# Two feed-forward layers around a gated scan on one core: the routing chain one work item sooner, the last tile's output columns two items later

## The chip, the cores and the metric

The kernel runs on one core of one Trainium2 chip. The metric is the device time of one launch in microseconds (us). Before the change the median of three runs is 1924.82 us (1924.46 to 1926.60). Engines are named as the profile names them: PE is TensorE (PEld its weight loads), DVE VectorE, ACT ScalarE, POOL GpSimd, SP the engine that here issues most DMAs.

## The reference, cut to what matters

Input x is 8 x 512 tokens of 256 values (4096 tokens). Three layers follow each other:

```python
x = x + 0.5 * ffn(layernorm(x))
x = x + attn(layernorm(x))
x = x + 0.5 * ffn(layernorm(x))

def ffn(x):                       # D=256, hidden 512, 8 experts, top 2, one shared expert
    shared_out = (silu(x @ sw1) * (x @ sw3)) @ sw2
    logits = x @ router_w.T + experts_bias
    rw, sel = top_k(logits, 2);  rw = softmax(rw)
    moe_out = sum over the two chosen experts e of rw_e * (silu(x @ w1[e]) * (x @ w3[e])) @ w2[e]
    return moe_out + shared_out

def attn(x):                      # 16 heads of 16
    h = rmsnorm(x) * norm_w;  v = h @ W_v.T
    gates = softmax((h @ W_a.T).reshape(..., 16, 16, 17));  a0, A = gates[..., 0], gates[..., 1:]
    state[t] = A[t] @ state[t-1] + a0[t] * v[t]        # a scan over 512 steps
    return x + state @ W_out.T
```

## The kernel before, in words

Products are made of float16 halves: a value is split into a high and a low part, and a product is three matmuls (high x high, high x low, low x high). The program has three blocks one after the other, with a barrier between them: `ffn` for the first layer ("block 1" below), `attention`, and `ffn` again ("block 2").

**An ffn block.** Its work is cut into items of 256 tokens. The 16 *shared* items use the shared expert. The 39 *sparse* items hold the (token, expert) pairs sorted by expert. 12 shared items come first in block 1 and 8 in block 2 (`early`), then the sparse ones, then the other shared ones. While the first shared items run, the *routing chain* works out which token goes to which sparse item. An item n on PE (`item`, L569) is: `up` of half 0 (L546, 24 matmuls), the transposes of the next item's rows (L472, 8), `down` of half 0 of item n-1 (L561, 12), `up` of half 1 (24), `down` of half 1 of item n-1 (12). For each half ACT makes the silu (`half`, L741), DVE multiplies (L972, semaphore `hid_ok`), ACT makes the high part (L748), DVE the low part (L978, `h_lo`). The `up` of a half waits for the `hid_ok` of two halves before; `down` waits for `h_lo`. DVE also adds a shared item's result to x (`add_y`, L985).

**The routing chain.** On DVE, in this order: `best_logits` (L869, L872), `best_experts` (L877, L879), `members` (L882 to L887); PE: `ranks` (L509, L510), which waits for `members`; DVE: `counts` (L901 to L911), `slots` (L915 to L921), `tiles` (L926 to L929), `shares` (L892 to L895), `places` (L934 to L937), then four times `one_hots` (L945, L947), each followed on PE by `tokens_of_slots` (L517, semaphore `inv_ok`); last `decode` (L954 to L965), which releases the gathers of token rows on POOL's queue (L1073) and, in block 1, SP's loads of the weights of the last two experts. Every engine runs its instructions in the order written, so where a step stands between the halves of an item sets what it delays:

```python
            item(0, 0, None, (best_logits, best_experts))
            item(1, 1, 0, (members, None))
            item(2, 0, 1, (shares, counts))
            item(3, 1, 2, (slots, tiles))
            places()
```

The first function of a pair runs between the two halves of the item, the second behind it.

**Weights in block 1.** 24 parts of expert weights are scaled and rounded by ACT (L54, L59; two parts an item, between the halves) and their low parts made by POOL (`part_low`, L65, the parts numbered i). POOL stops ahead of one part until all four `tokens_of_slots` are done. The last six parts (the two experts whose weights SP loads late, two buffers) run behind POOL's first four gathers. The first sparse item waits on PE for all 24.

**The end of attention (the drain).** The last two tiles' output is copied, transposed and multiplied while the normalised rows for block 2's router are already made: for each n of 16, PE does `products(n)` (L214) and `rows_turned(n + 2)` (L204); ACT `columns(n)` (L229) and `row(n + 2)` (L246, up to n + 2 = 7 also L240); POOL (n below 8) or DVE the low part (L259). Between them stand, for the last tile, PE `out_transpose` (L1353) and `out_product` (L1304), ACT `out_columns` (L1486, L1489) and `output` (L1495), POOL the low part (L1585) and the addition to x (L1592, `x_add`). DVE takes the last tile's statistics (L287) at n = 12 behind `x_add`; ACT then takes the root (L222) and DVE goes on. `by_act` is 8.

Of the kernel before, what the change touches and what calls it, by code (L numbers as in the profile page):

```python
# [369 lines left out]
def ffn(nc, g, tag, a, out):  # L370
# [5 lines left out]
    with ExitStack() as ctx:  # L376
# [89 lines left out]
        def _(pe):  # L466
# [115 lines left out]
            if first:  # L582
                pe.wait_ge(loading.split_lo, n_shared)
            item(0, 0, ws, None, lambda: shared_rows(1, 1), nothing)
            item(1, 1, ws, ws, lambda: shared_rows(2, 2), nothing)
            ranks()
            item(2, 0, ws, ws, lambda: shared_rows(3, 3), nothing)
            for n in range(3, 7):
                item(n, n % 2, ws, ws, lambda: shared_rows(n + 1, n + 1), lambda: pe.wait_ge(y_sh, n - 2))
                if n >= 5:  # L590
                    tokens_of_slots(2 * (n - 5))
                    tokens_of_slots(2 * (n - 5) + 1)
            if early > 8:
                with pe.Fori(0, (early - 8) // 2) as q:
                    m, n = 2 * q + 7, 2 * q + 8
# [32 lines left out]
            with pe.Fori(0, (SPARSE - 5) // 2) as q:  # L628
                n = 2 * q + 3
# [178 lines left out]
        def _(dve):  # L808
# [114 lines left out]
            def tiles():  # L923

                passed3 = passed.rearrange("p (n e) -> p n e", e=NE)
                then(dve.tensor_tensor(passed3, g.iota[:, NE + SHARED:].unsqueeze(2).broadcast_to((P, SPARSE, NE)),  # L926
                                       tend.unsqueeze(1).broadcast_to((P, SPARSE, NE)), ALU.is_ge))
                then(dve.tensor_reduce(prod[:, 0:SPARSE], passed3, AX.X, ALU.add))
                then(dve.tensor_scalar(g.texp, prod[:, 0:SPARSE], NE - 1.0, None, ALU.min))  # L929

            def places():


                then(dve.tensor_scalar(slot_a, slot_f, 1.0 / P, 0.5 - 0.5 / P, ALU.mult, ALU.subtract))  # L934
                then(dve.tensor_scalar(slot_a, slot_a, 12582912.0, None, ALU.add))
                then(dve.tensor_scalar(slot_a, slot_a, 12582912.0, None, ALU.subtract))
                then(dve.scalar_tensor_tensor(out=slot_b, in0=slot_a, scalar=-float(P), in1=slot_f, op0=ALU.mult, op1=ALU.add))  # L937
                dve.engine_nop().then_inc(slots_ok, 1)

            def one_hots(c):  # L940
                if c >= 2:
# [56 lines left out]
                if extra[1]:  # L998
                    extra[1]()

            item(0, 0, None, (best_logits, best_experts))
            item(1, 1, 0, (members, None))
            item(2, 0, 1, (shares, counts))
            item(3, 1, 2, (slots, tiles))
            places()
            item(4, 0, 3, (lambda: one_hots(0), lambda: one_hots(1)))
            item(5, 1, 4, (None, lambda: one_hots(2)))
            item(6, 0, 5, (lambda: one_hots(3), decode))
            item(7, 1, 6)
            if early > 8:  # L1010
                with dve.Fori(4, early // 2) as q:
# [41 lines left out]
        def _(pool):  # L1053
# [5 lines left out]
            if first:  # L1059
# [1 line left out]
                for n in range(n_shared):  # L1061
                    loading.shared_low(pool, n)
                for i in range(n_whole * n_shared):
                    if i == 9:
                        pool.wait_ge(inv_ok, PAIRS // CHUNK)
                    part_low(i)

# [86 lines left out]
def attention(nc, g, a):  # L1154
    with ExitStack() as ctx:
# [137 lines left out]
        def _(pe):  # L1293
# [118 lines left out]
            for n in range(SHARED):  # L1412
# [3 lines left out]
                if n == 1:  # L1416
                    pe.wait_ge(ot_full, last - LAG_A + 1)
                    out_product(last, product_slot(last - LAG_A))
                if n == by_act - 1:
                    pe.wait_ge(o_sb, last - LAG_A + 1)  # L1420
                    out_transpose(last, turned_slot(last - LAG_O))
                if n == by_act:
                    pe.wait_ge(ot_full, last - LAG_A + 2)
                    out_product(last + 1, product_slot(last + 1 - LAG_A))

        @block.scalar
        def _(act):
# [102 lines left out]
            for n in range(SHARED):  # L1530
# [7 lines left out]
                    out_columns(k, turned_slot(k))  # L1538
                if n == 3:
                    output(k, product_slot(k))  # L1540
                if n == by_act - 1:
                    out_columns(k + 1, turned_slot(k + 1))
                if n == by_act:
                    output(k + 1, product_slot(k + 1))

        @block.gpsimd
# [283 lines left out]
```

## Time and profile before

| what | value |
|---|---|
| median of 3 runs | 1924.82 us |
| the profiled execution: its own time | 1926.45 us |
| the profiled execution: span, first to last instruction | 1924.4 us |
| mean granted TensorE clock | 0.947 |
| block 1's first twelve shared items on PE | 69 to 201 us |
| the drain of attention | 1370 to 1419 us |
| block 2's first eight shared items on PE | 1421 to 1515 us |

The span and what lies around it make up the execution's own time: 2.05 us lie outside the span. The engines' shares of busy time are means over very different stages. For this change three stretches matter, the last three rows of the table. In the lists of waits, a row says who waited for whom, how long in total, how often, and the longest.

### The profile page before, as it was taken

The numbers are of one execution on the slowest core, as the hardware profiler recorded it, in microseconds if no ns is written. First come the engines' busy times: TensorE is split into PE (matmuls) and PEld (weight loads), VectorE is DVE, ScalarE is ACT, GpSimd is POOL, SyncE is SP. The second block draws the span as 40 slices with busy tenths as digits, with TensorE's granted clock in tenths as the row PEclk, the third lists the DMA queues.
The fourth block names the chain that finished last, engine by engine and source line by source line (L and its number), as shares of the span: only waits on it lengthen the run. The fifth ranks groups of instructions, "written<-read, shape, count | busy, mean of one in ns | idle before, by whom it ended". The sixth has DMA issues, their size and how long they took to land. (4 is left out here: it accounts for less than half of the span.)

```text
span 1924.4 us, 42825 instructions
## 1 busy us (share of the span) xinstructions
PE 1625.3 (84%) x14384; PEld 1268.6 (66%) x14385; DVE 1277.3 (66%) x3983; ACT 853.0 (44%) x1592; POOL 907.9 (47%) x1253
## 2 busy tenths in 40 slices
PE   2788799999993788888888888887369899999996
PEld 2576699998972445555555555554258699989995
DVE  6687333333359389999999999999957433333356
ACT  3765444444433434444444444443544344444442
POOL 1325344444412467777777777777300244444410
PEclk9998899999995899999999999999569899999998
DMA  9601222222236388999989999899352121221236
GB/s 181 225 1 36 81 98 93 95 95 88 87 100 196 86 222 228 234 225 228 218 228 232 231 225 225 221 232 230 70 184 102 34 64 62 65 65 62 57 103 178
DMA packets 208505, 273.65 MB, mean 142 GB/s; under 512 B 78896, under 2 KB 185904, under 8 KB 204016
## 3 DMA queue, kind: packets, MB, share of 16 engines
q1 hardware_dynamic: 191744, 226.00, 44.8%
q0 software_dynamic: 16624, 45.91, 7.7%
q8 instruction: 76, 1.25, 0.3%
q14 instruction: 61, 0.50, 0.1%
HBM read 149.70 MB, written 122.16 MB: 141 GB/s over the span
## 5 line engine op out<-in xcount | busy, mean ns | idle before, releaser
L546 PE MATMUL psum<-work,expert_weights 128*128 128x256 f16 x5280 | 629.1, 277 | 21.9 <-POOL expert_weights L65 9.8
L546 PEld LDWEIGHTS psum<-work,expert_weights 128*128 (+1 forms) x5280 | 523.2, 99 | 92.9 <-issue 14.4
L1304 PE MATMUL psum<-gate_weights,work 128*128 128x272 f16 (+1 forms) x3840 | 481.6, 270 | 7.0 <-POOL work L1585 3.7
L972 DVE SCALAR_TENSOR_TENSOR work<-work,psum 128x512 f32<-128x512 f32 x220 | 151.0, 686 | 377.7 <-ACT work L741 377.3
L1304 PEld LDWEIGHTS psum<-gate_weights,work 128*128 128x128 f16 x3840 | 314.7, 98 | 120.7 <-issue 62.8
L1073 POOL DMA_INDIRECT work<-token_rows,tokens_of_slots x156 | 152.8, 979 | 386.0 <-PE psum L472 256.7
L561 PE MATMUL psum<-expert_weights,work 128*128 (+1 forms) x2640 | 325.2, 273 | 2.1 <-DVE work L978 2.1
L741 ACT ACTIVATE work<-psum 128x512 f32<-128x512 f32 x220 | 130.8, 595 | 352.9 <-PE psum L546 352.3
L978 DVE TENSOR_TENSOR work<-work 128x512 f16<-128x512 f32 x220 | 163.8, 744 | 168.8 <-ACT work L748 168.8
L561 PEld LDWEIGHTS psum<-expert_weights,work 128*128 128x128 f16 x2640 | 253.4, 98 | 31.5 <-issue 1.8
L1469 ACT ACTIVATE expert_weights<-psum 128x544 f32<-128x544 f32 x256 | 159.5, 623 | 202.4 <-PE psum L1337 202.4
L1656 DVE TENSOR_REDUCE work<-psum 128x16 bf16<-128x272 f32 x512 | 220.3, 430 | 28.0 <-PE psum L1304 28.0
L1720 DVE TENSOR_REDUCE psum<-expert_weights 128x16 f32<-128x272 f32 x512 | 227.2, 444 | 16.7
L1563 POOL TENSOR_TENSOR work<-expert_weights 128x512 f32<-128x512 f32 x128 | 169.3, 1323 | 101.9 <-ACT expert_weights L1469 101.9
L748 ACT ACTIVATE work<-work 128x512 f16<-128x512 f32 x220 | 138.5, 629 | 170.6 <-DVE work L972 170.5
L1715 DVE TENSOR_TENSOR expert_weights<-expert_weights,psum 128x256 f32<-128x256 f32 x512 | 209.4, 409 | 4.4 <-DMA expert_weights<-gates 4.4
L1080 POOL DMA_INDIRECT expert_outputs<-gate_weights,places_of_slots x156 | 154.8, 992 | 96.2 <-ACT gate_weights L769 51.6
L1566 POOL TENSOR_TENSOR work<-work 128x256 f32<-128x256 f32 (+2 forms) x384 | 183.3, 477 | 30.1
L1474 ACT ACTIVATE work<-psum 32x128 bf16<-32x128 bf16 x256 | 67.6, 264 | 197.8 <-PE psum L1331 197.7
L1331 PE MATMUL psum<-work 128*32 128x128 bf16 x256 | 58.8, 230 | 92.1 <-DVE work L1656 92.1
L1331 PEld LDWEIGHTS psum<-work 128*32 128x32 bf16 x256 | 23.7, 92 | 164.3 <-DVE work L1656 161.6
L1679 DVE RECIPROCAL expert_weights<-expert_weights 128x16 f32<-128x16 f32 x512 | 124.2, 243 | 0.0
(179 smaller groups left out, 1495.6 us busy)
## 6 DMA issues: line engine op xcount, KB each, us to landing
gates<-expert_weights SPq DMA_DIRECT2D x128, 576.0 KB, 6.5
expert_weights<-gates SPq DMA_DIRECT2D x128, 576.0 KB, 7.4
work<-expert_outputs SPq DMA_DIRECT2D x64, 256.0 KB, 3.3
expert_weights<-in_w SPq DMA_DIRECT2D x18, 512.0 KB, 10.5
split_weights<-expert_weights SPq DMA_DIRECT2D x18, 512.0 KB, 2.7
expert_weights<-split_weights SPq DMA_DIRECT2D x1, 9216.0 KB, 36.7
token_rows<-gate_weights SPq DMA_DIRECT2D x2, 4096.0 KB, 14.6
expert_weights<-in_W_a POOLq DMA_DIRECT2D x17, 256.0 KB, 4.5
```

Of the source, the lines that this page charges most:

```text
L546: last = pe.matmul(ps[:, h, c * ITEM:(c + 1) * ITEM], g.wf[:, bass.ds(wbase + off, P)], xt[par][:, lx, k], start=(i == 0), stop=(i == 5))
L561: last = pe.matmul(yp[:, par, s * D:(s + 1) * D], hb[2 * par + h][:, lh, c, s * P:(s + 1) * P], g.wf[:, bass.ds(wbase + off, D)], start=(h ...
L978: dve.tensor_tensor(hb[2 * par + h][:, 1].rearrange("p c t -> p (c t)"), hid[h], hb[2 * par + h][:, 0].rearrange("p c t -> p (c t)"), ALU. ...
L1073: pool.indirect_dma_start(rows[n % 2][:, s * D:(s + 1) * D], None, g.xn_dram, bass.IndirectOffsetOnAxis(ap=g.tok[:, c:c + 1], axis=0)).the ...
L1080: pool.indirect_dma_start(g.outs, bass.IndirectOffsetOnAxis(ap=g.place[:, c:c + 1], axis=0), yst[n % 2][:, s * D:(s + 1) * D], None).then_ ...
L1304: last = pe.matmul(out, left[:, l, k], right[r][:, k], start=(i == 0), stop=(i == 5))
L1469: act.activation(gate[par][:, 2 * j:2 * j + 2, 0:GATE], lp[r][:, :, 0:GATE], ACT.Exp, scale=1.0 / WS).then_inc(ex_ok, 1)
L1563: pool.tensor_tensor(t4, e[:, :, :, 1:9], e[:, :, :, 9:17], ALU.add).then_inc(tr, 1)
L1566: pool.tensor_tensor(tree[:, :, 0:wd], tree[:, :, 0:wd], tree[:, :, wd:2 * wd], ALU.add).then_inc(tr, 1)
L1656: dve.tensor_reduce(mx[r][:, h % 2 * M:h % 2 * M + M], lp[r][:, h % 2, 0:GATE].rearrange("p (i j) -> p i j", j=M + 1), AX.X, ALU.max).then ...
L1715: dve.tensor_tensor(rows[:, :, 1:], rows[:, :, 1:], prev.unsqueeze(1).broadcast_to((P, M, M)), ALU.mult).then_inc(sc, 1)
L1720: dve.tensor_reduce(dots, rows, AX.X, ALU.add).then_inc(sc, 1)
```

## The change

It moves work on PE, DVE, ACT and POOL in the two ffn blocks and in the drain, and changes no instruction's shape.

```diff
@@ PE, ffn
             item(0, 0, ws, None, lambda: shared_rows(1, 1), nothing)
+            ranks()
             item(1, 1, ws, ws, lambda: shared_rows(2, 2), nothing)
-            ranks()
             item(2, 0, ws, ws, lambda: shared_rows(3, 3), nothing)
             for n in range(3, 7):
                 item(n, n % 2, ws, ws, lambda: shared_rows(n + 1, n + 1), lambda: pe.wait_ge(y_sh, n - 2))
-                if n >= 5:
-                    tokens_of_slots(2 * (n - 5))
-                    tokens_of_slots(2 * (n - 5) + 1)
+                if n in (4, 5):
+                    tokens_of_slots(2 * (n - 4))
+                    tokens_of_slots(2 * (n - 4) + 1)
@@ DVE, ffn: the release of slots_ok moves from the end of places() to the end of tiles()
-            item(0, 0, None, (best_logits, best_experts))
-            item(1, 1, 0, (members, None))
-            item(2, 0, 1, (shares, counts))
-            item(3, 1, 2, (slots, tiles))
+            best_logits()
+            best_experts()
+            members()
+            item(0, 0, None)
+            item(1, 1, 0, (counts, slots))
             places()
-            item(4, 0, 3, (lambda: one_hots(0), lambda: one_hots(1)))
-            item(5, 1, 4, (None, lambda: one_hots(2)))
-            item(6, 0, 5, (lambda: one_hots(3), decode))
+            item(2, 0, 1, (tiles, shares))
+            item(3, 1, 2, (lambda: one_hots(0), lambda: one_hots(1)))
+            item(4, 0, 3, (None, lambda: one_hots(2)))
+            item(5, 1, 4, (lambda: one_hots(3), decode))
+            item(6, 0, 5)
             item(7, 1, 6)
@@ POOL, block 1
                 for i in range(n_whole * n_shared):
-                    if i == 9:
+                    if i == 7:
                         pool.wait_ge(inv_ok, PAIRS // CHUNK)
                     part_low(i)
@@ PE, the drain
-                if n == by_act - 1:
+                if n == by_act + 1:
                     pe.wait_ge(o_sb, last - LAG_A + 1)
                     out_transpose(last, turned_slot(last - LAG_O))
-                if n == by_act:
+                if n == by_act + 2:
                     pe.wait_ge(ot_full, last - LAG_A + 2)
                     out_product(last + 1, product_slot(last + 1 - LAG_A))
@@ ACT, the drain
-                if n == by_act - 1:
+                if n == by_act + 1:
                     out_columns(k + 1, turned_slot(k + 1))
-                if n == by_act:
+                if n == by_act + 3:
                     output(k + 1, product_slot(k + 1))
```

DVE at the start of block 1's shared items, before (L972 and L978 are the two DVE steps of one half of an item, L869 to L887 are `best_logits`, `best_experts` and `members`, L985 is `add_y`):

```order
L972 SCALAR_TENSOR_TENSOR work<-work,psum 128x512
L978 TENSOR_TENSOR work<-work 128x512
L869 SCALAR_TENSOR_TENSOR work<-psum,router_bias 128x256
L872 MAX work<-work 128x8 x32
L972 SCALAR_TENSOR_TENSOR work<-work,psum 128x512
L978 TENSOR_TENSOR work<-work 128x512
L877 MAX_INDEX gate_weights<-work 128x8 x32
L879 TENSOR_TENSOR gate_weights<-work 128x32
L972 SCALAR_TENSOR_TENSOR work<-work,psum 128x512
L978 TENSOR_TENSOR work<-work 128x512
L882 CAST gate_weights<-gate_weights 128x64
L885 TENSOR_TENSOR work<-iota,gate_weights 128x256 x2
```

The three steps are spread over one and a half items. The same place on DVE now:

```order
L869 SCALAR_TENSOR_TENSOR work<-psum,router_bias 128x256
L872 MAX work<-work 128x8 x32
L877 MAX_INDEX gate_weights<-work 128x8 x32
L879 TENSOR_TENSOR gate_weights<-work 128x32
L882 CAST gate_weights<-gate_weights 128x64
L885 TENSOR_TENSOR work<-iota,gate_weights 128x256 x2
L887 TENSOR_TENSOR gate_weights<-work 128x256
L972 SCALAR_TENSOR_TENSOR work<-work,psum 128x512
L978 TENSOR_TENSOR work<-work 128x512
```

All three steps stand ahead of the first half of item 0.

PE at the same place, before (L546 is `up`, L561 `down`, L472 the transposes of rows, L509 and L510 `ranks`):

```order
L472 MATMUL psum<-identity,gate_weights 128x128 x8
L546 MATMUL psum<-work,expert_weights 128x256 x48
L472 MATMUL psum<-identity,gate_weights 128x128 x8
L561 MATMUL psum<-expert_weights,work 128x256 x12
L546 MATMUL psum<-work,expert_weights 128x256 x24
L561 MATMUL psum<-expert_weights,work 128x256 x12
L509 MATMUL psum<-gate_weights,before 128x256
L510 MATMUL psum<-gate_weights,ones 128x256
```

`ranks` stands behind item 1. PE at this place now:

```order
L472 MATMUL psum<-identity,gate_weights 128x128 x8
L546 MATMUL psum<-work,expert_weights 128x256 x24
L509 MATMUL psum<-gate_weights,before 128x256
L510 MATMUL psum<-gate_weights,ones 128x256
L546 MATMUL psum<-work,expert_weights 128x256 x24
```

`ranks` has moved between items 0 and 1.

ACT in the drain, before, from `row(9)` (L229 is `columns`, L246 `row`, L1486 and L1489 `out_columns`, L1495 `output`, L222 the root for the last four tiles):

```order
L246 ACTIVATE gate_weights<-work 128x2x256
L1486 ACTIVATE work<-psum 128x256
L1489 ACTIVATE work<-psum 128x256
L229 ACTIVATE work<-psum 128x1024
L246 ACTIVATE gate_weights<-work 128x2x256
L1495 ACTIVATE work<-psum 128x256
L229 ACTIVATE work<-psum 128x1024
```

The two copies stand behind `row(9)` and the output behind `row(10)`. ACT in the drain now, from `row(11)` on (the line numbers of the copies are 3 higher in the changed file):

```order
L246 ACTIVATE gate_weights<-work 128x2x256
L1489 ACTIVATE work<-psum 128x256
L1492 ACTIVATE work<-psum 128x256
L229 ACTIVATE work<-psum 128x1024
L246 ACTIVATE gate_weights<-work 128x2x256
L229 ACTIVATE work<-psum 128x1024
L246 ACTIVATE gate_weights<-work 128x2x256
L1498 ACTIVATE work<-psum 128x256
L229 ACTIVATE work<-psum 128x1024
L222 ACTIVATE std<-mean_var,eps 128x4
```

The copies moved two steps on, the output three, and it is now the last but one ahead of the root.

## Rows read from the trace of the kernel before

**Rows 1.** The page: busy us (share of the span) xinstructions of each engine.

```profile
PE 1625.3 (84%) x14384; PEld 1268.6 (66%) x14385; DVE 1277.3 (66%) x3983; ACT 853.0 (44%) x1592; POOL 907.9 (47%) x1253
```

**Rows 2.** PE's waits, 1421 to 1515 us (block 2): us in total, times, longest.

```profile
PE psum L517 <- DVE gate_weights L947: 9.0, 3, 6.2
PE psum L509 <- DVE gate_weights L887: 4.3, 1, 4.3
PE psum L472 <- DMA work<-token_rows,tokens_of_slots: 2.2, 1, 2.2
PE psum L546 <- DVE work L972: 1.6, 1, 1.6
```

**Rows 3.** PE's waits, 68.9 to 212 us (block 1); L509's reads as in rows 2.

```profile
PE psum L546 <- POOL expert_weights L65: 9.8, 1, 9.8
PE psum L517 <- DVE gate_weights L947: 9.6, 3, 6.2
PE psum L546 <- DVE work L972: 8.1, 4, 2.6
```

**Rows 4.** Timeline of DVE, block 2: start, us, line, operation, count [idle before].

```profile
1429.70 2.27 DVE L872 MAX8 work<-work 128x8 f32<-128x8 f32 x32
...
1440.83 0.88 DVE L885 TENSOR_TENSOR work<-iota,gate_weights 128x256 f32<-128x256 f32 x2
...
1469.56 3.65 DVE L945 TENSOR_SCALAR work<-lanes,gate_weights,token_numbers 128x128 f16<-128x128 f16 x16
1473.12 1.45 DVE L947 TENSOR_TENSOR gate_weights<-lanes,gate_weights 128x1248 f16<-128x1248 f16 x1
```

**Rows 5.** Chain of waits in order of time: start, us, what (`best_experts` of block 2).

```profile
1434.08 4.37 DVE gate_weights L877 x33
```

**Rows 6.** Timeline of PE, block 2: half 0 of items 2, 6, 7, 8 and 9.

```profile
1442.46 4.45 PE L546 MATMUL psum<-work,expert_weights 128*128 128x256 f16 x24
...
1482.91 2.78 PE L546 MATMUL psum<-work,expert_weights 128*128 128x256 f16 x24
...
1499.90 5.09 PE L546 MATMUL psum<-work,expert_weights 128*128 128x256 f16 x24
...
1514.59 2.78 PE L546 MATMUL psum<-work,expert_weights 128*128 128x256 f16 x24
...
1522.90 2.78 PE L546 MATMUL psum<-work,expert_weights 128*128 128x256 f16 x24
```

**Rows 7.** Stretches: us, busy (x) of PE, PEld, DVE, ACT, POOL, clock, DMA.

```profile
1442.20:1446.70 4.50, 4.47 (x26) 3.30 (x27) 1.87 (x3) 2.14 (x3) 0.00 (x0) 0.62 0.94 405
```

**Rows 8.** Timeline of PE, block 1: items 5, 6 and the first sparse one.

```profile
130.13 2.79 PE L546 MATMUL psum<-work,expert_weights 128*128 128x256 f16 x24 [2.52 <-DVE work L972]
...
137.73 2.78 PE L546 MATMUL psum<-work,expert_weights 128*128 128x256 f16 x24
...
211.30 3.95 PE L546 MATMUL psum<-work,expert_weights 128*128 128x256 f16 x21 [9.85 <-POOL expert_weights L65]
```

**Rows 9.** Timeline of DVE, block 1.

```profile
101.91 2.21 DVE L978 TENSOR_TENSOR work<-work 128x512 f16<-128x512 f32 x1 [0.70 <-ACT work L748]
...
111.69 1.78 DVE L920 TENSOR_TENSOR gate_weights<-work,gate_weights 128x256 f32<-128x256 f32 x1
```

**Rows 10.** Timeline of POOL, block 1.

```profile
101.44 2.14 POOL L65 TENSOR_TENSOR expert_weights<-expert_weights 128x1024 f16<-128x1024 f32 x1 [5.97 <-ACT expert_weights L59]
...
182.92 1.33 POOL L1073 DMA_INDIRECT work<-token_rows,tokens_of_slots  x1 [0.15 <-issue]
```

**Rows 11.** Timeline of ACT, the drain.

```profile
1398.90 0.38 ACT L1486 ACTIVATE work<-psum 128x256 f16<-128x256 f32 x1 [2.28 <-PE psum L1353]
...
1404.12 0.38 ACT L1495 ACTIVATE work<-psum 128x256 f32<-128x256 f32 x1 [3.13 <-PE psum L1304]
...
1410.14 0.29 ACT L222 ACTIVATE std<-mean_var,eps 128x4 f32<-128x4 f32 x1
```

**Rows 12.** Timeline of DVE, the drain: the last tile's statistics.

```profile
1408.01 0.42 DVE L287 BATCH_NORM_STATS2 stats<-x_tokens 128x6 f32<-128x256 f32 x1
```

More of the change, by code:

```diff
@@ L929, in tiles @@
                 then(dve.tensor_scalar(g.texp, prod[:, 0:SPARSE], NE - 1.0, None, ALU.min))
+                dve.engine_nop().then_inc(slots_ok, 1)
             def places():
@@ L937, in places @@
                 then(dve.scalar_tensor_tensor(out=slot_b, in0=slot_a, scalar=-float(P), in1=slot_f, op0=ALU.mult, op1=ALU.add))
-                dve.engine_nop().then_inc(slots_ok, 1)
             def one_hots(c):
```

## The prediction

> **What bounds the kernel now.** I read the page first. PE is busy 84% of the span and DVE 66% [rows 1], but these are means: the sparse items run back to back on PE, the gated scan in the middle does not, and the change touches neither. It touches three stretches, so I took the list of PE's waits for each, and behind it the timelines.
>
> In block 2 PE waits four times for the routing chain [rows 2]: 4.3 us for `members` ahead of `ranks`, 9.0 us in three waits for one-hots, 1.6 us for a DVE half that stands behind a one-hot, and 2.2 us for the first gathered rows. The reader is to see that every one of them ends with the routing chain or with an item's DVE half queued behind it: DVE decides here, PE follows. A full item without waits takes 8.31 us (1522.90 - 1514.59, [rows 6]). Block 1 shows the same list, with more waits behind DVE halves (8.1 us in four) [rows 3], and at its end a wait of 9.85 us for POOL's last low part of the weights [rows 8]. In the drain ACT stands still 2.28 us ahead of the two copies and 3.13 us ahead of the output [rows 11].
>
> Time is saved where a wait goes. A wait that stays the same relative to the items costs what it cost before. Since the number of items doesn't change, the rule for the sum is: how much sooner does the same point of the chain come, less one item.
>
> **Block 2, the cleanest case (POOL computes nothing here).** `members` can start when the router's last product is done, about 1419.2, since DVE is idle then. It takes some 0.45 for the logits, 2.27 + 0.04 for the 32 maxima, 4.4 for the indices, 0.2, and 1.5 for `members` [rows 4, 5]: ready at 1428.1. PE finishes `up` of both halves of item 0 at about 1429.5, so `ranks` no longer waits: 4.3 us go. The price is that the first DVE half of item 0 runs at 1428.1 instead of 1427.2. What is queued behind it is ACT's high part, DVE's low part and PE's `up` of item 1, which is at 1429.8 at the earliest: covered with 1 us to spare. Were the cover gone, it would cost 0.9.
>
> After the wait for `ranks`, 24 matmuls took 4.45 instead of 2.78 us; the granted clock of that stretch is 0.62, so part of it lay at 1.2 GHz rather than 2.4 [rows 6, 7]. Without the idle time that goes too: 1.7 us.
>
> Next, the 1.6 us behind the first one-hots. DVE now has `counts`, `slots` and `places` in item 1, `tiles` and `shares` in item 2. Adding the steps up (a half 0.7 + 0.7 with ACT's 0.7 between, `add_y` 0.6, `counts` 2.4, `slots` 3.4, `places` 1.0, `tiles` 1.3, `shares` 1.0, one-hots 3.65 + 1.45 less overlap, about 5.0 [rows 4]), DVE finishes half 1 of item 3 at 1459.4. PE, without the wait at item 2, is at item 2 at 1438.1 and reaches half 1 of item 4 at 1438.1 + 2 x 8.31 + 4.4 = 1459.1. The wait falls from 1.6 to about 0.3 us; I take 1.4 us as gained. The wait for the second one-hots (2.3 us) stays, so item 5 starts at 1467.2, where before item 6 started at 1482.91 [rows 6]: 15.7 sooner, less 8.3, is 7.4.
>
> From there items 4 and 5 now are items 5 and 6 before, to the wait of 6.2 us for the last one-hots included. Then comes the difference. Before, item 7 followed with the gather still on its way: 1499.90 to 1514.59, 14.7 us for an item of 8.3 [rows 6]. Now item 6 follows, which needs no gathered rows. It still starts at the low clock (5.09 instead of 2.78, 2.3 us more), 10.6 us, and item 7, at the high one, takes 8.3 with its rows landed some 5 us ahead. 14.7 - 10.6 is 4.1 us gained. Block 2 in all: 4.3 + 1.7 + 1.4 + 4.1 = 11.5 us.
>
> **Block 1.** The same moves, but here ACT also splits weights, and POOL's low parts stand in DVE's way. The trace shows it: the DVE step L978 that began at 101.91, half a microsecond into a low part on POOL (101.44 for 2.14), took 2.21 where others take 0.7, and a product in `slots` took 1.78, where the same step in block 2 took 0.43 [rows 9, 10]. Steps of DVE that read PSUM, as L972, kept their 0.7 beside low parts.
>
> Walking block 1 with these steps and no collision but the one on the first one-hots (which takes 6.8 before and after, as one low part falls on it in both), DVE is done with half 1 of item 3 at 112.0, against 130.1 for half 1 of item 4 before [rows 8]: 18.1 sooner, less one item of 8.3, is 9.8. That is the upper bound. Low parts 3, 4 and 5 now fall on `slots`, on a low step of item 2 and on `shares`, at 1.35 + 1.5 + 1.3 by the two rows just quoted (the third is an estimate between them). That gives 116.1 and 5.7 us. The lower bound: were each of the six low parts of items 0 to 2 to cost its full 2.14 instead of the 4.15 together, 8.7 more, no more than half of it on the path, 1.4 us would be left. I take 5.7, since it is built from collisions that this trace shows.
>
> Does the end of block 1 follow? PE waits there for POOL, not for DVE [rows 8]. POOL's queue is: low parts up to the hold, the hold until the last `inv_ok`, the parts behind it, four gathers from 182.92 [rows 10], then the last six parts with SP's loads between. The hold moves from part 9 to part 7, that is by one item's two parts, and so does its release: five parts are waiting at the release before and after. ACT's part 12 waits for POOL's part 8, which is now the second behind the release, about 4.4 us after it, while ACT is held by `decode` for longer: covered. SP's loads of the late weights are released by `decode`, 18 us sooner, and have landed anyway. So this chain hangs on ACT's item 9, which comes with the items: the wait of 9.85 stays and the whole end moves by 5.7.
>
> A rule on this belongs here. The Trainium skill, "SBUF — State Buffer", section "SBUF: two separate sides", says that VectorE and GpSimd share one port pair as an exclusive lock, held for a whole instruction, and that whichever starts first blocks the other. The DVE row of 2.21 us beside the low part agrees. By that rule POOL could also be the one that waits, which would lengthen the split chain; in this trace the low parts keep to 2.1 us, so I give this nothing.
>
> **The drain.** The copies move from n = 7 to n = 9, the output from n = 8 to 11. The 2.28 us ahead of the copies are not a late transfer: PE's transpose stands behind `rows_turned`, which waits for the low part of the row that ACT has just made. At n = 9 the order is the same, so the same 2.3 us come back. The output now stands behind one more `columns` and `row`, so of the 3.13 about 1.5 stay. But `x_add` of the last tile comes later: by the same steps at 1408.5, while DVE took the last statistics at 1408.01 [rows 12]. DVE now waits there. What follows is the root on ACT: before it began at 1410.14, after ACT's own backlog [rows 11]; now it begins when DVE's variances are out, 1408.5 + 0.4 + 0.4 = 1409.35. I take 0.8 us gained. Bounds: 3.1 if the whole wait of the output went, 2 us lost if `x_add` came a further 2.8 us later, behind one more of POOL's or ACT's steps.
>
> **The sum.** 11.5 + 5.7 + 0.8 = 18.0 us against the profiled execution of 1926.45, that is 1908.4. The profiled execution is 1.6 above the median of the runs, so against 1924.82 it is 1906.8.
>
> **The rivals.**
> - Block 1 gains in full. For it: ACT's rounding of parts shifts with the items, so the low parts may miss DVE's steps. Against it: DVE is nearly always at work there now. 9.8 instead of 5.7: 1902.7.
> - Block 1 gains almost nothing, since collisions or ACT's exp and its two table loads (which now meet item 2 without the wait for `ranks` to hide in) take it: 1.4 instead of 5.7, and a first one-hot wait in block 2 that stays: 1924.8 - 10.1 - 1.4 - 0.8 = 1912.5.
> - The change doesn't do what it says: the chain's work on DVE merely moves ahead, PE waits at other places, and only the gather wait and the one for `ranks` in block 2 go, 2.2 + 4.3: 1918.3. Against it: DVE was idle for over 10 us at the start of both blocks, and the moved work fills that time.
> - Slower: the clock. PE now meets more short waits in items 3 to 5 of block 1. If they held the granted clock at the lower level there, three items would cost up to 8.3 us more each, 25 in all, and in block 1 the DVE-bound time hides less than 6 of it; with the other gains of 18 the time would be 1924.8 - 18 + 19 = 1925.8, and with the same in one item of block 2 (8.3 more) 1934. It decides from three items at the lower level on. Against it: the waits of 2.5 us in items 4 and 5 before left the next `up` at 2.79 [rows 8]. On this the Trainium skill's "TensorE: Matmul & The Clock Gate", section "Part 1", says that throttled is the default state and activity releases it; the 0.62 behind the 4.3 us wait [rows 7] agrees.
>
> **How the numbers follow.** The forecast 60%, block 1 in full 17%, block 1 almost nothing 15%, chain merely moved 5%, slower or about even by the clock 3%. The predicted time is the forecast's, 1906.8. The range reaches to both neighbours, 1901.5 to 1913.5; it leaves out the last two cases and little more. What a measurement can tell here is about 0.2%, 3.9 us: faster than 1920.9 are the first four cases nearly in full, 95%; the same 3%; slower 2%.
>
> **What would show each step right or wrong.** In the changed profile PE's waits for `members` (L509) are gone in both blocks, and the 24 matmuls behind `ranks` take 2.8 us; the one-hot waits keep some 9 to 10 us a block. Block 2's eight shared items last about 81.5 us instead of 93.1 (1421.5 to 1514.6), with no wait for gathered rows. The twelve of block 1 last some 5.7 us less, with DVE steps of over 1.5 us in `slots` and `shares`, and the wait for POOL stays near 9.9. In the drain ACT again waits about 2.3 ahead of the copies, and DVE waits for `x_add`. The prediction is wrong if block 1's end doesn't follow its items, if a new wait of PE for ACT's silu or row copies (L733, L741) of over 3 us shows in items 2 to 4, or if `up` keeps taking 5 us there.

## The result, and the profile after

The changed kernel takes 1908.89 us (median of 4 runs, 1906.32 to 1909.65) against 1925.39 for the kernel before on the same chip: a ratio of 0.9912, 95% interval 0.9894 to 0.9929, or 16.5 us. Forecast were 18.0 us, and a time of 1906.8 with a range of 1901.5 to 1913.5.

The page's line of busy time, beside [rows 1]: the engines do the same work, with the same counts on each.

```profile
PE 1622.4 (85%) x14384; PEld 1270.2 (67%) x14385; DVE 1279.8 (67%) x3983; ACT 853.6 (45%) x1592; POOL 907.9 (48%) x1253
```

PE's waits of the changed kernel in block 2 (1414 to 1500 us; us in total, times, longest), beside [rows 2]:

```profile
PE psum L517 <- DVE gate_weights L947: 9.0, 3, 6.2
PE psum L546 <- ACT work L733: 1.1, 1, 1.1
...
PE psum L546 <- DVE work L972: 0.2, 1, 0.2
```

The waits for `members` (L509) and for the gathered rows are gone, that for a DVE half is 0.2 instead of 1.6, and the one for one-hots is what it was. The timeline of PE there, the two items whose starts carry the sum:

```profile
1478.16 1.22 PE L517 MATMUL psum<-gate_weights,work 128*128 128x78 f16 x16 [6.24 <-DVE gate_weights L947]
1479.18 3.96 PE L546 MATMUL psum<-work,expert_weights 128*128 128x256 f16 x24
...
1488.66 2.78 PE L546 MATMUL psum<-work,expert_weights 128*128 128x256 f16 x24
1491.28 0.61 PE L472 MATMUL psum<-identity,work 128*128 128x128 f16 x8
...
1496.97 2.78 PE L546 MATMUL psum<-work,expert_weights 128*128 128x256 f16 x24
```

Item 6 (1479.18) follows the last one-hots, item 7 (1488.66) needs no wait, and item 8, the first sparse one, starts at 1496.97. The block began at 1417.31, so up to there it lasts 79.7 us, where it lasted 93.1 [rows 6].

PE's waits in block 1 (66 to 205 us), beside [rows 3]:

```profile
PE psum L546 <- DVE work L972: 10.8, 4, 4.7
PE psum L517 <- DVE gate_weights L947: 7.0, 2, 6.2
```

Less is left of the one-hot waits, more of those behind DVE halves: 17.8 us in the two lines together, as before (17.7). The gain of this block is the wait for `members` (L509), gone from the list. The timeline of PE shows half 1 of item 4 and half 0 of items 5 and 7 (before: [rows 8]), and the first sparse item:

```profile
117.11 5.30 PE L546 MATMUL psum<-work,expert_weights 128*128 128x256 f16 x24 [3.95 <-DVE work L972]
...
125.13 2.78 PE L546 MATMUL psum<-work,expert_weights 128*128 128x256 f16 x24
...
155.00 2.79 PE L546 MATMUL psum<-work,expert_weights 128*128 128x256 f16 x24 [1.91 <-DVE work L972]
...
206.01 5.30 PE L546 MATMUL psum<-work,expert_weights 128*128 128x256 f16 x24 [9.31 <-issue]
```

The timeline of DVE in the same stretch names what it met (POOL's low parts 0 to 6 began at 79.91, 82.46, 86.76, 92.61, 101.62, 104.52 and 111.36, each 2.12 to 2.14 us long):

```profile
80.38 2.21 DVE L978 TENSOR_TENSOR work<-work 128x512 f16<-128x512 f32 x1 [0.77 <-ACT work L748]
...
86.81 0.29 DVE L909 TENSOR_REDUCE gate_weights<-work 128x8 f32<-128x128 f32 x1
87.13 1.79 DVE L910 TENSOR_TENSOR_SCAN gate_weights<-gate_weights 128x8 f32<-128x8 f32 x1
...
92.82 2.19 DVE L917 SCALAR_TENSOR_TENSOR gate_weights<-gate_weights 128x256 f32<-128x256 f32 x1
...
102.44 1.86 DVE L978 TENSOR_TENSOR work<-work 128x512 f16<-128x512 f32 x1 [0.70 <-ACT work L748]
...
104.82 1.87 DVE L892 TENSOR_SCALAR gate_weights<-gate_weights 128x32 f32<-128x32 f32 x1
...
109.55 5.55 DVE L945 TENSOR_SCALAR work<-lanes,gate_weights,token_numbers 128x128 f16<-128x128 f16 x16
```

The drain, ACT's timeline, beside [rows 11]: the wait ahead of the copies is the same 2.28 us, that ahead of the output is 1.70 instead of 3.13, and the root begins at 1405.90.

```profile
1398.58 0.38 ACT L1489 ACTIVATE work<-psum 128x256 f16<-128x256 f32 x1 [2.28 <-PE psum L1356]
...
1403.81 0.38 ACT L1498 ACTIVATE work<-psum 128x256 f32<-128x256 f32 x1 [1.70 <-PE psum L1307]
...
1405.90 0.30 ACT L222 ACTIVATE std<-mean_var,eps 128x4 f32<-128x4 f32 x1 [0.80 <-DVE mean_var L265]
```

And DVE's, beside [rows 12], which now waits for the last tile's sum:

```profile
1405.03 0.43 DVE L287 BATCH_NORM_STATS2 stats<-x_tokens 128x6 f32<-128x256 f32 x1 [3.63 <-POOL x_tokens L1595]
```

For the comparisons below, three stretches are read off PE's timeline of each profile: block 1 from its first `up` to the first sparse item, block 2 from its first `up` to item 8, and the drain from the first `row` transposes (L204) to block 2's first `up`.

| profile | block 1 | drain | block 2 |
|---|---|---|---|
| before | 142.4 | 47.5 | 93.1 |
| changed | 136.8 | 47.0 | 79.7 |
| changed, again (e10) | 137.9 | 47.0 | 81.8 |
| e1, block 2 alone | 141.8 | 47.5 | 81.1 |
| e2, block 1 alone | 138.4 | 47.5 | 93.8 |
| e3, drain alone | 140.9 | 47.0 | 94.3 |
| e4, parts that read nothing | 132.6 | 47.0 | 81.5 |
| e5, hold at 6 | 137.9 | 47.0 | 81.4 |
| e6, hold at 9 | 137.2 | 47.0 | 81.8 |
| e7, gathers sooner | 133.8 | 47.0 | 81.6 |
| e8, drain's order | 136.6 | 44.7 | 80.0 |
| e9, both of e7, e8 | 133.8 | 44.7 | 81.0 |

The same code varies by 1.5 us from profile to profile in block 1 (before, e1, e3) and by 2.1 in block 2; the drain repeats to 0.1. A single pair of profiles is therefore good to about 2 us in each block: the first pair alone gives 5.5 us for block 1, the averages 4.2. The long stretch between block 1 and the drain, which no run changes, lies between 1162.5 and 1165.7 us.

### The profile page after: what moved, and what is told of

It reads as the page before. It is cut to its first block and busy times, and to the rows that moved or that the text cites. A ratio compares the mean times of both kernels' runs of the same rounds, so it can differ in the third digit from the quotient of the medians.

```text
span 1907.1 us, 42823 instructions
## 1 busy us (share of the span) xinstructions
PE 1622.4 (85%) x14384; PEld 1270.2 (67%) x14385; DVE 1279.8 (67%) x3983; ACT 853.6 (45%) x1592; POOL 907.9 (48%) x1253
## 5 line engine op out<-in xcount | busy, mean ns | idle before, releaser
L546 PE MATMUL psum<-work,expert_weights 128*128 128x256 f16 x5280 | 625.1, 276 | 22.8 <-DVE work L972 11.0
L546 PEld LDWEIGHTS psum<-work,expert_weights 128*128 (+1 forms) x5280 | 521.9, 99 | 90.9 <-issue 16.9
L972 DVE SCALAR_TENSOR_TENSOR work<-work,psum 128x512 f32<-128x512 f32 x220 | 150.9, 686 | 353.3 <-ACT work L741 352.9
L561 PE MATMUL psum<-expert_weights,work 128*128 (+1 forms) x2640 | 324.6, 273 | 1.6 <-DVE work L978 1.6
L978 DVE TENSOR_TENSOR work<-work 128x512 f16<-128x512 f32 x220 | 164.5, 748 | 166.9 <-ACT work L748 166.9
L561 PEld LDWEIGHTS psum<-expert_weights,work 128*128 128x128 f16 x2640 | 253.8, 98 | 30.3 <-DVE work L978 1.4
L748 ACT ACTIVATE work<-work 128x512 f16<-128x512 f32 x220 | 138.4, 629 | 158.9 <-DVE work L972 158.8
```

The lines of the kernel that those rows point to most:

```text
L546: last = pe.matmul(ps[:, h, c * ITEM:(c + 1) * ITEM], g.wf[:, bass.ds(wbase + off, P)], xt[par][:, lx, k], start=(i == 0), stop=(i == 5))
L561: last = pe.matmul(yp[:, par, s * D:(s + 1) * D], hb[2 * par + h][:, lh, c, s * P:(s + 1) * P], g.wf[:, bass.ds(wbase + off, D)], start=(h ...
L748: act.activation(hb[2 * par + h][:, 0].rearrange("p c t -> p (c t)"), hid[h], ACT.Copy).then_inc(h_hi, 1)
L972: dve.scalar_tensor_tensor(out=hid[h], in0=hid[h], scalar=AS / WS, in1=up_[:, h], op0=ALU.mult, op1=ALU.mult).then_inc(hid_ok, 1)
L978: dve.tensor_tensor(hb[2 * par + h][:, 1].rearrange("p c t -> p (c t)"), hid[h], hb[2 * par + h][:, 0].rearrange("p c t -> p (c t)"), ALU. ...
```

## The experiments

**e1, block 2 alone.** In block 2 the new order of DVE's steps, `ranks` and the slots' products one item sooner; block 1 and the drain as before.

```
-            item(0, 0, None, (best_logits, best_experts))
-            item(1, 1, 0, (members, None))
+            if not first:          # the new order; else the old one
+                best_logits(); best_experts(); members()
+                item(0, 0, None)
+                item(1, 1, 0, (counts, slots))
```

> The kernel before with the routing chain and ranks moved in block 2 alone. My theory: the gain of block 2 stands by itself. 11.5 us were forecast, 13.4 us were seen between block 2's first up and its first sparse item, of which about 2 us are a shorter stretch at the lower granted clock (4.16 instead of 5.01 us, 3.96 instead of 5.09 us for 24 matmuls). So 11.5 to 13.5 us faster than before, some 1912.5; block 2's eight shared items last 79.5 to 82 us. Rival (part of the gain comes from elsewhere, or needs the drain): under 9 us.

Measured: 1911.86 us (5 runs) against 1924.18, ratio 0.9940, interval 0.9926 to 0.9953: 11.5 us less (9.0 to 14.2). PE's waits in block 2 (in e1 and e2 the lines are numbered 5 higher: L952 is L947, L977 is L972):

```profile
PE psum L517 <- DVE gate_weights L952: 7.6, 2, 5.3
PE psum L546 <- ACT work L738: 1.1, 1, 1.1
```

The block is worth its term, and it needs nothing of the other two parts; the rival, under 9 us, lies at the interval's edge.

**e2, block 1 alone**, with the hold at part 7: the same edit under `if first`.

> The kernel before with the routing chain, ranks and POOL's hold moved in block 1 alone. My theory: 5.3 to 5.7 us, since the three low parts that fall on slots, a low step of item 2 and shares take 4 of the 9.8 us; the first sparse item starts at about 206 us instead of 211.3. Then about 1919.7. Rival (in the timed runs most of block 1's gain is given back in the stretch behind it, where the changed kernel's profile was 1.7 us longer): 2 to 4 us faster, 1921 to 1923.

Measured: 1922.26 us (11 runs), ratio 0.9989, interval 0.9980 to 0.9998: 2.1 us less, 0.4 to 3.8. Its PE waits in block 1:

```profile
PE psum L546 <- DVE work L977: 10.8, 3, 4.3
...
PE psum L517 <- DVE gate_weights L952: 7.4, 2, 6.2
```

The stretch itself is 2.5 to 4 us shorter than the three profiles with the old block 1; the runs say no more than 3.8. The 5.3 to 5.7 that I expected are outside, and the time is in the rival's range of 2 to 4 us. The rival's reason isn't borne out: from the first sparse item to the drain e2's profile takes 1162.5 us, the kernel before 1162.8, so nothing is given back there.

**e3, the drain alone**: the copies at n = 9 and the output at n = 11, both blocks as before.

```
-                if n == by_act - 1:     # ACT: copies
+                if n == by_act + 1:
-                if n == by_act:         # ACT: output
+                if n == by_act + 3:
```

> The kernel before with only the drain's copies and output moved. My theory: 0.6 to 0.8 us faster, within what can be measured; in the profile ACT waits 2.3 us ahead of the copies again, 1.7 ahead of the output, and DVE now waits 3.6 us for x_add. Rival (the output's wait of 3.1 us was all on the path): 3 us faster.

Measured: 1925.14 us (11 runs), ratio 1.0002, interval 0.9993 to 1.0011. Nothing that can be measured; the stretch is 0.5 us shorter in the trace. The wait ahead of the copies is there in this kernel too:

```profile
1403.56 0.38 ACT L1486 ACTIVATE work<-psum 128x256 f16<-128x256 f32 x1 [2.28 <-PE psum L1353]
```

**e4, low parts that read nothing.** Block 1's low parts 0 to 5 become memsets on POOL, so that POOL works at the same places without reading; the low halves of those weights are left zero. On part 6, which falls on the first one-hots, nothing is changed.

```
+                if i < 6:
+                    c_ = e * WEXP + ALL_PARTS[n] + PART
+                    pool.memset(g.wf[:, c_:c_ + PART], 0.0).then_inc(split_lo, 1)
+                    return
```

> The changed kernel, with POOL's low parts 0 to 5 of block 1 replaced by memsets of the same 1024 columns (the low halves of two experts' weights are left out as zero), so that POOL reads nothing from SBUF there. My theory (collisions with low parts cost 4.1 us of block 1): DVE's steps L978, L910, L917, L892 take their usual 0.2 to 0.7 us, PE's first wait for DVE's L972 falls from 4.7 to under 1.5 us, block 1's shared items end 3.5 to 4.5 us sooner and so does the launch, 1904.8. Rival (DVE's slow steps are not on the path, ACT's exp and table loads set item 3's start): under 1 us, since the PE wait then ends with ACT.

Measured: 1904.85 us (4 runs), ratio 0.9891, interval 0.9876 to 0.9906, the time that was expected, though the interval overlaps that of the changed kernel. DVE's timeline, the six rows of the steps that were longer in the changed kernel:

```profile
80.27 0.69 DVE L978 TENSOR_TENSOR work<-work 128x512 f16<-128x512 f32 x1 [0.77 <-ACT work L748]
...
86.90 0.17 DVE L910 TENSOR_TENSOR_SCAN gate_weights<-gate_weights 128x8 f32<-128x8 f32 x1
...
90.99 0.42 DVE L917 SCALAR_TENSOR_TENSOR gate_weights<-gate_weights 128x256 f32<-128x256 f32 x1
...
98.86 0.69 DVE L978 TENSOR_TENSOR work<-work 128x512 f16<-128x512 f32 x1 [0.70 <-ACT work L748]
100.07 0.17 DVE L892 TENSOR_SCALAR gate_weights<-gate_weights 128x32 f32<-128x32 f32 x1
...
103.44 5.55 DVE L945 TENSOR_SCALAR work<-lanes,gate_weights,token_numbers 128x128 f16<-128x128 f16 x16
```

Five steps are back at their clean length, 7.8 us less in all (1.52, 1.62, 1.77, 1.17 and 1.70), and the one-hots under part 6, which still reads, keep their 5.55. The memsets are shorter than the low parts as well (0.95 us). The steps at 80.27, 86.90 and 90.99 began inside one, so for them it is the kind of POOL's work that counts; L892 at 100.07 met none. POOL's timeline has the first memset, which ran beside the step at 80.27 and cost it nothing:

```profile
79.77 0.95 POOL L1062 MEMSET expert_weights<- 128x1024 f16 x1 [19.60 <-ACT expert_weights L59]
```

What it is worth for the items, from PE's timeline of this kernel (half 1 of item 4, half 0 of items 5 and 7):

```profile
111.02 4.46 PE L546 MATMUL psum<-work,expert_weights 128*128 128x256 f16 x24 [3.04 <-DVE work L972]
...
118.62 2.78 PE L546 MATMUL psum<-work,expert_weights 128*128 128x256 f16 x24
...
148.92 4.46 PE L546 MATMUL psum<-work,expert_weights 128*128 128x256 f16 x24 [2.81 <-DVE work L972]
```

Half 1 of item 4 comes 6.1 us sooner (111.02 for 117.11), item 5 6.5, the first sparse item 4.4 (201.66 for 206.01): the matmuls of item 7 took 4.46 instead of 2.79 behind a wait of 2.81 instead of 1.91. So the collisions cost 6.1 us on DVE's way to item 4 and some 4 at the end of the block.

**e5 and e6, the hold's place.** The low parts pause for the one-hots ahead of part 6 instead of 7, and ahead of part 9 as before the change.

```
-                    if i == 7:
+                    if i == 6:          # e5;  e6: if i == 9:
```

> The changed kernel with POOL's hold ahead of part 6 instead of 7, so that no low part falls on the first one-hots. By the collision theory the one-hots L945 take 3.65 instead of 5.55 us, the wait at half 1 of item 4 falls by 1.9 us; against it a sixth low part now stands behind the release, beside decode, which gets about 1 us longer at most. Net 1 to 2 us faster than the changed kernel, 1907. Rival (decode takes all of it back, or ACT's part 12 then waits for part 8): 0 or slower.

> The changed kernel with POOL's hold left at part 9, as before the change. Two more low parts run beside the one-hots of item 3 and 4: each lengthens a one-hot by up to 1.9 us, and both are on the path, +3 us; behind the release three instead of five low parts fall on decode, which gets some 4 us shorter and takes PE's wait of 1.9 us at item 7 with it. Net 1 to 2 us slower than the changed kernel, or equal. Rival (the hold is what makes the change work): 4 us or more slower.

Measured: e5 1910.02 us (5 runs), ratio 0.9918, 0.9904 to 0.9931; e6 1908.48 (5 runs), 0.9916, 0.9902 to 0.9929. Neither differs from the changed kernel. In e5 the first one-hots took 3.66 instead of 5.55 us and the wait of item 4's half fell from 3.95 to 1.59, but one more part then stood behind the release and reached into `decode`; DVE's and PE's timelines of e5:

```profile
108.17 3.66 DVE L945 TENSOR_SCALAR work<-lanes,gate_weights,token_numbers 128x128 f16<-128x128 f16 x16
...
150.48 2.04 DVE L964 TENSOR_TENSOR work<-work 128x78 f32<-128x78 f32 x1
```
```profile
153.54 4.12 PE L546 MATMUL psum<-work,expert_weights 128*128 128x256 f16 x24 [4.24 <-DVE work L972]
```

L964 takes 0.24 in the changed kernel, and item 7 waited 1.91 there. e6 is the mirror: three parts behind the release instead of five, so two of the five long steps of `decode` are short (L961 and L963, 0.24 us) and PE has no wait at item 7; against it the second one-hots take 5.50. What a part doesn't cost at one end it costs at the other. My expectation for e5 (1 to 2 us faster) was wrong, its rival right; for e6 I had expected 1 to 2 us slower or equal, and it is equal.

**e7, gathers sooner.** The four gathers of block 1 go ahead of conversion part 12 in POOL's queue.

```
+                    if i == 12:
+                        pool.wait_ge(tok_ok, 1)
+                        pool.wait_ge(xn_saved, 16)
+                        gather(0)
+                        gather(1)
```

> The changed kernel with POOL's first four gathers ahead of low part 12, in the gap behind the five released parts, rather than behind part 17. My theory: block 1's end hangs on POOL's queue, where the gathers (5.5 us) stand ahead of parts 18 and 19, and each pair of late weights is loaded behind the low part of the pair before; without them the pairs start 2 to 3 us sooner and PE's wait at the first sparse item falls from 9.3 to 6 to 7 us: 2.5 us faster, 1906.4. Rival (ACT's items set the start of each pair): under 0.5 us.

Measured: 1907.47 us (4 runs), ratio 0.9911, 0.9896 to 0.9926: not told apart from the changed kernel. In the trace the block is 3.0 us shorter (4.1 against the second profile of it), and the last wait, 9.31 us in the changed kernel, is:

```profile
202.84 5.30 PE L546 MATMUL psum<-work,expert_weights 128*128 128x256 f16 x24 [6.23 <-issue]
```

**e8, the drain's order.** PE's transposes and expert product of the last tile go ahead of `rows_turned` in the same item, ACT's copies to n = 8 and the output to n = 9.

```
+                if n == by_act:
+                    pe.wait_ge(o_sb, last - LAG_A + 1)
+                    out_transpose(last, turned_slot(last - LAG_O))
+                if n == by_act + 1:
+                    pe.wait_ge(ot_full, last - LAG_A + 2)
+                    out_product(last + 1, product_slot(last + 1 - LAG_A))
```

> The changed kernel with PE's out_transpose at n = 8 and out_product at n = 9, each ahead of rows_turned instead of behind it, and ACT's copies and output at n = 8 and 9. My theory (the 2.28 us ahead of the copies are the order of PE's queue, not a late transfer): ACT's wait ahead of the copies falls below 1 us, DVE no longer waits 3.6 us for x_add, and the drain gets 2 to 4 us shorter, 1906. Rival (the head outputs are not in yet at n = 8): PE waits for the DMA ahead of L1356 and the drain is as long or longer.

Measured: 1905.79 us (4 runs), ratio 0.9903, 0.9888 to 0.9918; the drain is 2.3 us shorter in the trace, which the runs are too few to tell from the changed kernel. ACT's two waits fall, and DVE has none:

```profile
1393.54 0.38 ACT L1489 ACTIVATE work<-psum 128x256 f16<-128x256 f32 x1 [0.72 <-PE psum L1356]
...
1396.99 0.38 ACT L1498 ACTIVATE work<-psum 128x256 f32<-128x256 f32 x1 [1.36 <-PE psum L1307]
```
```profile
1399.44 0.42 DVE L287 BATCH_NORM_STATS2 stats<-x_tokens 128x6 f32<-128x256 f32 x1
```

The wait was PE's queue, not a late transfer.

**e9, both e7 and e8, and e10, the changed kernel again**, on one chip. The edits of e9 are the two diffs above; e10 has none.

> The two edits that shortened a stretch each, together on the changed kernel: the four gathers of block 1 issued ahead of the twelfth conversion part, and the drain's transposes and expert product ahead of the turned rows in TensorE's queue, with their copies one item sooner. If the two places are independent, block 1 takes 3.0 us less than the changed kernel's 136.8 (the wait ahead of the first sparse item 6.2 instead of 9.3) and the drain 2.3 less than its 47.0, and the time is 1908.9 - 3.0 - 2.3 = 1903.6 us. Rival: a part is given back behind (the scatter or the next block's transfers come no sooner than before), and the time is within 1 us of the better of the two alone, 1905 to 1907, though both stretches are shorter in the trace.

> The changed kernel once more, on the same chip as the one with both edits, for its stretches in a second profile. If the single profiles are a fair sample, block 1 (first up projection to first sparse item) is again 136 to 138 us, the drain 47.0, block 2 up to item 8 79 to 81, and the time 1908 to 1910. Rival: the short stretches of low clock in block 2 (4.16 and 3.96 us for 24 matmuls against 5.0 and 5.1 in the kernel before) were chance, and block 2 is 1 to 2 us longer here.

Measured: e9 1905.09 us (4 runs), ratio 0.9900, 0.9885 to 0.9915; e10 1909.51 (5 runs), 0.9916, 0.9903 to 0.9930. The two medians differ by 4.4 us where 5.3 were expected; both stretches are short in full (133.8 and 44.7). By its time of 1905.1 it lies at the rival's edge, and by its ratio it is only 0.6 us better than e8 alone (0.9903), as the rival says; by the difference on its chip it is nearer to the sum. The runs don't decide between them. Its median is the lowest here of a version that computes everything, but not told apart from e8's. Against the kernel before on its chip (1924.43) the changed kernel's median is 14.9 us less in e10, where the first measurement gave 16.5. In e10 block 2 takes 81.8 us instead of 79.7. The first `up` of the block, in the changed kernel's first profile and then in e10's:

```profile
1417.31 4.16 PE L546 MATMUL psum<-work,expert_weights 128*128 128x256 f16 x24 [1.12 <-ACT work L733]
```
```profile
1416.40 5.30 PE L546 MATMUL psum<-work,expert_weights 128*128 128x256 f16 x24 [1.12 <-ACT work L733]
```

Stretches of 24 matmuls behind waits for one-hots, at items 5 and 6 (us, busy of PE, PEld, DVE, ACT, POOL, granted clock, DMA), in the same order:

```profile
1462.19:1464.97 2.78, 2.78 (x29) 2.50 (x28) 1.38 (x3) 1.71 (x3) 0.00 (x0) 1.00 0.00 0
1479.18:1483.14 3.96, 3.96 (x31) 3.14 (x29) 3.35 (x12) 0.26 (x1) 0.88 (x1) 0.70 0.01 4
```
```profile
1462.51:1466.96 4.45, 4.45 (x29) 3.38 (x28) 3.05 (x7) 1.71 (x3) 0.00 (x0) 0.62 0.00 0
1479.50:1484.38 4.88, 4.88 (x31) 3.59 (x29) 3.53 (x12) 0.26 (x1) 1.49 (x2) 0.56 0.04 8
```

The same two groups, with clocks of 1.00 and 0.70 in one profile and 0.62 and 0.56 in the other. The short ones were chance, as the rival said. Only two of the three differences lengthen the block. Up to item 5 e10 is 1.2 us longer, from the first `up`, and from item 6 to item 8 it is 0.9 longer. Between items 5 and 6 both profiles take 16.99 us: there the last one-hots decide, and the 1.67 us that PE lost in item 5 only shorten its waits (5.25 us for the last one-hots instead of 6.24, and 0.50 ahead of the third ones gone).

## Why the prediction was right, and where it was off

**Block 2, forecast 11.5.** Right: e1 gives 11.5 (9.0 to 14.2) by itself, and the waits go as listed. The block was forecast at 81.5 us; nine profiles of the new order lie between 79.7 and 81.8. The small wait left at item 4, forecast 0.3, is 0.2. Part of the first profile's 79.7 is luck, since three groups of matmuls were short in it (e10).

**Block 1, forecast 5.7.** Too large. By the table it is 4.2 us (three profiles of the old block average 141.67; the changed one, e2, e8 and e10, which have the same new block, 137.43), and e2's runs give 2.1, 3.8 at most. The step that failed is the sum of collisions. I had low parts 3, 4 and 5 cost 1.35 + 1.5 + 1.3 = 4.15 us. Those three cost 1.77 (L917), 1.17 (L978 at 102.44) and 1.70 (L892), 4.6 together. But two steps that I had counted clean were hit as well, L978 of item 0 at 80.38 by the first part and a scan of `counts`, L910, at 87.13, for 1.52 and 1.62. Of all five, 7.8 us, e4 shows that 6.1 reach item 4. My clean walk was 1.0 us too long on the other side (half 1 of item 3 ends at 111.0 in e4, walked to 112.0), which by luck hid half of it: item 4's half came at 117.1, forecast 116.1. A further 0.4 went to that half's matmuls, at low clock behind the longer wait (5.30 us). The mechanism was right and its size was not: the gain lies between the value taken and the lower bound of 1.4. The waits for one-hots, which were to keep 9 to 10 us a block, are 7.0 us in block 1, and the waits behind DVE halves are 2.7 longer instead.

**The end of block 1.** That its wait for POOL stays: 9.85 before, 9.31 now, 9.02 in e10. Right. e7 shows what is in that wait: some 3 us of it are the four gathers in the same queue, which I had named without asking what they cost there.

**The drain, forecast 0.8.** 0.5 by seven profiles against three, too little for the runs to show (e3). The steps held: the 2.28 us came back to the hundredth, the output's wait was 1.70 for 1.5, DVE waits for the sum, and the root began when DVE let it. e8 confirms the cause that I gave for the 2.28.

**The rivals.** "Block 1 in full" needed parts that miss DVE's steps; nearly all of them hit, and only e4, at 1904.9, comes near its 1902.7, and it leaves out six low parts. "Block 1 almost nothing" is nearer to e2's runs than I had given it credit for, but its first one-hot wait in block 2 did not stay. "The chain merely moved" and "slower by the clock" are out: in items 3 to 5 of block 1 two groups of 24 matmuls took 4.45 and 5.30 us (the latter in the window below, at the clock's lower level throughout), the four others 2.78. The sign that I had named against the forecast, an `up` of 5 us in items 2 to 4, shows once, at item 4, and doesn't stay.

```profile
117.10:122.40 5.30, 5.29 (x25) 3.75 (x26) 4.65 (x18) 4.02 (x5) 0.00 (x0) 0.50 0.00 0
```

My reason against the clock was weaker than it read. I had quoted the wait of 2.52 us at item 5 in the kernel before, behind which the matmuls took 2.79. The other half of that item waited as long, and its 24 matmuls took 4.45:

```profile
121.41 4.45 PE L546 MATMUL psum<-work,expert_weights 128*128 128x256 f16 x24 [2.59 <-DVE work L972]
```

**The Trainium skill's rule** ("SBUF — State Buffer", "SBUF: two separate sides") is that a VectorE instruction with two SBUF inputs, or in a two-port mode, and a GpSimd instruction that reads SBUF exclude each other for whole instructions, and the first one blocks the other. That would also let POOL wait. I gave this nothing, since the low parts "keep to 2.1 us", and that reading missed one part. The first part behind the release begins just behind the start of a low step of DVE, and it takes 2.62 us, in the kernel before (155.67) as in the changed one; DVE's and POOL's timelines of the latter:

```profile
142.60 0.69 DVE L978 TENSOR_TENSOR work<-work 128x512 f16<-128x512 f32 x1 [0.69 <-ACT work L748]
```
```profile
142.66 2.62 POOL L65 TENSOR_TENSOR expert_weights<-expert_weights 128x1024 f16<-128x1024 f32 x1 [29.18 <-PE psum L517]
```

The idle time ahead of it is not the reason: the part at 79.91 follows 19.62 us of idle time and took 2.13. So POOL waited here, by 0.5 us, before and after the change alike, which leaves the sum as it was. Elsewhere DVE waited: its blocked steps end within 0.6 us of the part's end, down to the scan over 128x8. The trace agrees with the rule in both directions; only where the two starts lie 0.02 us apart (e7, DVE at 158.44, POOL at 158.46) did DVE wait although it is listed first.

**What stays open.** The terms by profile are 12.6 (block 2: three old ones average 93.7, nine new ones 81.1), 4.2 and 0.5, together 17.3 us, and the runs give 16.5 and, in e10, 14.9. The three parts alone, by their ratios, give 11.5 + 2.1 - 0.4 = 13.2, with intervals whose far ends add up to over 19. Whether the parts are worth more together than alone can't be told from these runs.

## What to carry to other kernels

When a chain of small steps is moved ahead into an engine's idle time, count the gain as the time by which the same point comes sooner, less one item, and walk through every step of it against what the neighbouring engine does at that moment, not only the ones that looked long before. A wait that stands behind another instruction in a queue moves with the place and doesn't shrink; changing the order of two instructions in that queue was worth more (2.3 us) than moving both by two items (0.5). And where two phases of an engine compete with a stream of fixed length, a pause in the stream only chooses which of them pays.

## What the runs showed of the hardware

- POOL's elementwise parts, which read SBUF, held up DVE's steps on tensors in SBUF of several kinds, whatever their size: a scan (0.17 to 1.79 us), a tensor_scalar (0.17 to 1.87), a tensor_tensor (0.69 to 2.21) and a scalar_tensor_tensor (0.42 to 2.19). Not all kinds: a reduction inside a part kept its 0.29 us (L909 at 86.81), and so did one of 0.42 in the kernel before (L921 at 111.24, part at 111.04) and the index searches of 0.15 to 0.16 (L877, part at 83.27). DVE's steps that read PSUM (L972) kept 0.67 to 0.69 us throughout. A POOL memset of the same tile, 0.95 us, held up none of the steps that began inside it (e4).
- Where DVE's step had begun first, by 0.06 us, POOL's part waited: 2.62 us instead of 2.13.
- The matmuls behind a wait varied with nothing changed. Behind the last one-hots of block 1, waited for 6.16 us both times, 24 of them took 3.65 us in e10 and 5.03 in the changed kernel's first profile; behind a wait of 2.30 or 2.31 us in block 2, 2.78 in that profile and 4.45 in e10. The latter cost the block nothing, since DVE decided what came next.
